# A graph network on one core: the result is turned by VectorE in blocks and added by GpSimd, and floored x1 less its mean is made by ScalarE

## The edit

`ot` is no longer transposed by TensorE. VectorE transposes it in blocks of 32x32 (`xt`), which leaves the blocks themselves where they were. So SyncE copies `x3` within SBUF with its blocks exchanged (`x3b`, 16 transfers for each group), GpSimd adds the two into `x4`, and SyncE stores `x4` with four transfers that put the blocks where they belong. `ot` is now made with the twice and the less one folded in: `nq` gets ln 2 as its bias. `cc` is made by ScalarE as the floor of x1 plus the negated mean `nm1`. `w_raw` shares its room with buffers of the gates. Besides, the order of the instructions in a step is new on every engine, some buffers are taken up one step earlier or later, and some semaphores of the setup are merged.

```diff
+            def swap_blocks(dst, src, sem):
+
                 for b in range(BLOCKS):
+                    for c in range(BLOCKS):
+                        sp.dma_start(dst[c * BLOCK:(c + 1) * BLOCK, :, b * BLOCK:(b + 1) * BLOCK],
+                                     src[b * BLOCK:(b + 1) * BLOCK, :, c * BLOCK:(c + 1) * BLOCK]).then_inc(sem, 16)
...
+                if on[-3]:
+                    sp.wait_ge(S["x3_done"], k - 3)
+                    wait(sp, S["x4_done"], k - 7)
+                    sp.sem_inc(S["tick"], 1)
+                    swap_blocks(x3b[:, s], x3[:, s], x3b_loaded[s])
...
-                    sp.dma_start(out_g[k - 1], x4[:, (s + 1) % 2]).then_inc(x_stored[(s + 1) % 2], 16)
+                    for c in range(BLOCKS):
+                        sp.dma_start(out_s[k - 5][c], x4[c * BLOCK:(c + 1) * BLOCK, q].rearrange("p g (b i) -> p (g b) i", i=BLOCK)).then_inc(x_stored[q], 16)
...
+                if on[-2]:
+                    pool.wait_ge(x3b_loaded[(s + 1) % 4], ((k - 3) // 4 + 1) * 16 * BLOCKS * BLOCKS)
+                    pool.wait_ge(S["xt_done"], k - 2)
+                    if u + p - 2 > 0:
+                        pool.wait_ge(x_stored[q], (u + p - 2) * 16 * BLOCKS)
+                    nc.gpsimd.tensor_tensor(x4[:, q], xt[:], x3b[:, (s + 1) % 4], ALU.add).then_inc(S["x4_done"], 1)
...
-                    nc.scalar.activation(nq[:], ne[:], ACT.Exp, scale=-1.0).then_inc(S["nq_done"], 1)
+                    nc.scalar.activation(nq[:], ne[:], ACT.Exp, bias=ln2[:], scale=-1.0).then_inc(S["nq_done"], 1)
...
+                if on[3]:
+                    act.wait_ge(S["nm1_done"], k + 3)
+                    for g in range(G):
+                        last = nc.scalar.activation(cc[:, g], x1[:, g], ACT.Relu, bias=nm1[:, g:g + 1])
+                    last.then_inc(S["c_done"], 1)
...
+                if on[-3]:
+                    dve.wait_ge(S["ot_done"], k - 3)
+                    wait(dve, S["x4_done"], k - 4)
+                    nc.vector.transpose(xt[:], ot[:]).then_inc(S["xt_done"], 1)
...
-                    nc.vector.scalar_tensor_tensor(x4[:, q], XB, -1.0, x3[:, (s + 1) % 4], ALU.add, ALU.add).then_inc(S["x4_done"], 1)
...
-                    for g in range(G):
-                        last = nc.vector.tensor_scalar(cc[:, g], x1[:, g], mv1[:, g, 0:1], mv1[:, g, 0:1], ALU.max, ALU.subtract)
-                    last.then_inc(S["c_done"], 1)
+                    nc.vector.tensor_scalar(nm1[:], mv1[:, :, 0], -1.0, None, ALU.mult).then_inc(S["nm1_done"], 1)
...
-                if on[0]:
-                    pe.wait_ge(S["ot_done"], k)
-                    transposes(XB, ot).then_inc(S["ot_psum"], 1)
```

More of the change, by code:

```diff
@@ L198, in graph_net @@
         xc_lo = sb("xc_lo", [P, G, P], f32r)
+        with nc.sbuf_tensor("w_raw", [P, N_SPLIT, P], f32) as w_raw:
+            pass
         ge = sb("ge", [P, 2, GP])
@@ L280, in graph_net, with wait @@
         x_stored = (S["x_stored_0"], S["x_stored_1"])
-        def wait(eng, sem, n):
+        x3b_loaded = [S[f"x3b_loaded_{i}"] for i in range(4)]
+        def wait(eng, sem, n, each=1):
             if n > 0:
-                eng.wait_ge(sem, min(n, NG))
+                eng.wait_ge(sem, each * min(n, NG))
         def steps(eng, body):
             def peeled(k):
-                body(k, k // 2, k % 4, {ahead: 1 <= k + ahead <= NG for ahead in range(-3, 6)})
-            for k in range(-4, NG + 4):
+                body(k, k // 2, k % 4, {ahead: 1 <= k + ahead <= NG for ahead in range(-8, 6)})
+            for k in range(-4, NG + 9):
                 peeled(k)
@@ new lines, in body @@
+                if on[-4]:
+                    sp.wait_ge(S["x4_done"], k - 4)
+                    sp.sem_inc(S["tick"], 1)
+                    for c in range(BLOCKS):
+                        sp.dma_start(out_s[k - 5][c], x4[c * BLOCK:(c + 1) * BLOCK, q].rearrange("p g (b i) -> p (g b) i", i=BLOCK)).then_inc(x_stored[q], 16)
+                if on[4]:
+                    wait(sp, S["deg_done"], k + 2)
+                    sp.sem_inc(S["tick"], 1)
+                    sp.dma_start(adj_in[:, q], adj_g[k + 3]).then_inc(adj_loaded[q], 16)
@@ L356, in _ @@
+                if on[3]:
+                    wait(sp, S["adj_t_done"], k + 1)
+                    sp.sem_inc(S["tick"], 1)
+                    for b in range(BLOCKS):
+                        sp.dma_start(adj_b[b * BLOCK:(b + 1) * BLOCK, p].rearrange("p g (c i) -> p (g c) i", i=BLOCK),
+                                     adj_s[k + 2][b]).then_inc(adj_b_loaded[p], 16)
             steps(sp, body)
-            sp.wait_ge(S["x_stored_0"], 16 * NG // 2)
-            sp.wait_ge(S["x_stored_1"], 16 * NG // 2)
+            sp.wait_ge(S["x_stored_0"], 16 * BLOCKS * NG // 2)
@@ L381, in body @@
                 p, q = s % 2, (s + 1) % 2
+                if on[1]:
+                    if k < 2:
+                        wait(pool, S["loads_consts"], N_CONSTS * 16)
+                    pool.wait_ge(S["x2_done"], k + 1)
+                    nc.gpsimd.tensor_tensor(x2b[:], x2[:], b2_bc[:].unsqueeze(1).broadcast_to([P, G, P]),
+                                            ALU.add).then_inc(S["x2b_done"], 1)
+                if k == 0:
+                    constants()
+                if on[1]:
+                    pool.wait_ge(S["pin2_done"], k + 1)
+                    nc.gpsimd.tensor_tensor(rs2[:], pin2[:], neg_half[:, 0:G], ALU.pow).then_inc(S["rs2_done"], 1)
@@ new lines, in body @@
+                if on[2]:
+                    pool.wait_ge(S["cin_done"], k + 2)
+                    nc.gpsimd.tensor_tensor(crs[:, q], cin[:], neg_half[:, 0:8], ALU.pow).then_inc(S["crs_done"], 1)
+                if on[0]:
+                    pool.wait_ge(S["pea_done"], k)
+                    nc.gpsimd.tensor_tensor(he[:], parity(ht[:, q], 0), pe_sb[:, 0], ALU.add).then_inc(S["he_done"], 1)
+                if on[2]:
+                    pool.wait_ge(S["pin1_done"], k + 2)
+                    nc.gpsimd.tensor_tensor(q1[:], pin1[:], neg_half[:, 0:G], ALU.pow).then_inc(S["q1_done"], 1)
@@ L394, in body @@
[L394 to L403, removed]
@@ L476, in body @@
                     nc.scalar.activation(inner(c1), by_parity, ACT.Relu, bias=bnb[:, 0:1], scale=bns[:, 0:1]).then_inc(S["c1_done"], 1)
+                if k == -1:
+                    act.wait_ge(S["w_sum_made"], 1)
+                    nc.scalar.activation(w_hi[:], w_raw[:], ACT.Copy).then_inc(S["weights_hi"], 1)
+                if on[2]:
+                    act.wait_ge(S["pre_done"], k + 2)
+                    nc.scalar.activation(sp_a[:], pre[:], ACT.Abs).then_inc(S["spa_done"], 1)
+                if on[1]:
                     act.wait_ge(S["conv1_done"], k + 1)
@@ L508, in body @@
                     last.then_inc(S["bb_done"], 1)
-                if on[0]:
-                    act.wait_ge(S["gez_done"], k)
-                    nc.scalar.activation(ge[:], ge[:], ACT.Ln, bias=1.0).then_inc(S["gl_done"], 1)
+                if on[1]:
+                    act.wait_ge(S["cs_done"], k + 1)
+                    nc.scalar.activation(cs_hi[:], cs[:], ACT.Copy).then_inc(S["cs_hi_done"], 1)
                 if on[3]:
@@ L517, in body @@
                 if on[0]:
+                    act.wait_ge(S["gez_done"], k)
+                    nc.scalar.activation(ge[:], ge[:], ACT.Ln, bias=1.0).then_inc(S["gl_done"], 1)
                     act.wait_ge(S["gl_done"], k)
@@ L537, in body @@
                     scaled(h2, x2, r2d, nm2, S["h2_done"], ACT.Relu)
+                if on[0]:
+                    act.wait_ge(S["vn_done"], k)
+                    nc.scalar.activation(ne[:], vn[:], ACT.Exp, bias=gb[:, 3:4], scale=-2.0).then_inc(S["ne_done"], 1)
                 if on[1]:
-                    act.wait_ge(S["l_psum"], k + 1)
-                    nc.scalar.activation(dlt[:], DLT, ACT.Copy).then_inc(S["dlt_done"], 1)
                     act.wait_ge(S["r_psum"], k + 1)
@@ L551, in body @@
                     nc.scalar.activation(z2t[:], GR, ACT.Copy).then_inc(S["z2t_done"], 1)
+                if on[3]:
+                    act.wait_ge(S["nmq_done"], k + 3)
+                    scaled(z1, cc, q1, nmq, S["z1_done"])
+                if on[0]:
+                    act.wait_ge(S["ne_done"], k)
+                    nc.scalar.activation(ne[:], ne[:], ACT.Ln, bias=1.0).then_inc(S["nl_done"], 1)
+                if on[1]:
+                    act.wait_ge(S["mp_done"], k + 1)
+                    nc.scalar.activation(msg[:], mp[:, :, 0:P], ACT.Relu).then_inc(S["msg_done"], 1)
+                if on[0]:
+                    act.wait_ge(S["nl_done"], k)
+                    nc.scalar.activation(nq[:], ne[:], ACT.Exp, bias=ln2[:], scale=-1.0).then_inc(S["nq_done"], 1)
+                if on[1]:
+                    act.wait_ge(S["dist_done"], k + 1)
+                    nc.scalar.activation(XB, XB, ACT.Exp, scale=2.0).then_inc(S["ex_done"], 1)
+                if on[3]:
+                    if k < 2:
```

(159 more changed lines are left out.)

407 lines of the change are left out of this document (123 added, 284 removed).

## The computation

```python
h = jnp.maximum(_layernorm(x, axis=-1), 0.0)
x = x + _L0_gnn_ref(h, adj, ...)              # the x1 of the kernel
h = jnp.maximum(_layernorm(x, axis=-1), 0.0)
x = x + _L1_gnn_ref(h, adj, ...)              # x2; begins with a second layer norm, of h
h = jnp.maximum(_layernorm(x, axis=-1), 0.0)
x = x + _L2_gnn_ref(h, adj, ...)              # x3
h = jnp.maximum(_layernorm(x, axis=-1), 0.0)
x = x + _L3_gnn_ref(h, adj, ...)              # convolution over 17 nodes, messages, GRU

# end of _L3_gnn_ref, with x its input h:
r = jax.nn.sigmoid(gi_r + gh_r)
z = jax.nn.sigmoid(gi_z + gh_z)
nn_ = jnp.tanh(gi_n + r * gh_n)
return (1.0 - z) * nn_ + z * x
```

## The kernel as it stood

| | before |
|---|---|
| time, median | 942.4 us |
| profiled execution | 943.33 us, span 939.8 us |
| TensorE busy, matmuls | 880.6 us (94%), 6368 |
| VectorE busy | 848.5 us (90%) |
| ScalarE busy | 801.4 us (85%) |
| GpSimd busy | 351.3 us (37%) |
| DMA packets, mean rate | 120966, 40 GB/s |
| chain that ended last | TensorE 90%, VectorE 4%, ScalarE 3% |

### Its profile

One profiled execution on the slowest core, in us unless ns is written; L12 is line 12 of the kernel. 1 busy time (PEld: TensorE's weight loads), 2 busy tenths in 40 slices (PEclk: granted clock), 3 DMA queues, 4 the chain that ended last, 5 costly groups with the idle time before them and its releaser, 6 DMA issues.

```text
span 939.8 us, 19550 instructions
## 1 busy us (share of the span) xinstructions
PE 880.6 (94%) x6368; PEld 825.1 (88%) x6368; DVE 848.5 (90%) x3282; ACT 801.4 (85%) x1794; POOL 351.3 (37%) x302
## 2 busy tenths in 40 slices
PE   2349999999999999999999999999999999999995
PEld 1348999999999999999999999999999999999984
DVE  4588999999999999999999999999999999999754
ACT  3547999999999999999998999999999999998863
POOL 3233443443434334334443444434434334342210
PEclk9959999999999999999999999999999999999997
DMA  6111111011112110211111011111110111200000
GB/s 168 34 34 35 35 47 46 16 43 45 36 46 47 46 42 17 46 35 46 46 46 46 30 29 46 35 46 46 46 47 14 44 44 37 47 12 13 12 12 23
DMA packets 120966, 37.19 MB, mean 40 GB/s; under 512 B 70048, under 2 KB 120608, under 8 KB 120736
## 3 DMA queue, kind: packets, MB, share of 16 engines
q1 hardware_dynamic: 120864, 35.94, 16.2%
HBM read 27.54 MB, written 8.39 MB: 38 GB/s over the span
## 4 chain that ended last, share of the span: by engine, by line
PE 90%; DVE 4%; ACT 3%; SPq 1%; issue 1%; DMA 1%; POOL 0%; DVEq 0%; ACTq 0%
PE bank_conv L862 12%; PE bank_conv L863 11%; PE bank_conv L864 11%; PE bank_c L855 9%; PE bank_a L855 6%; PE bank_a L849 5%; PE bank_hn L855 3%; PE bank_rb L964 3%; PE bank_in L855 3%; PE bank_rb L855 3%; PE bank_z L862 2%; PE bank_rb L863 2%; PE bank_z L864 2%; PE bank_rb L864 2%; PE bank_rb L862 2%; PE bank_z L863 2%
## 5 line engine op out<-in xcount | busy, mean ns | idle before, releaser
L862 PE MATMUL bank_conv<-c_hi,w_hi 128*128 128x264 f32 (+1 forms) x544 | 161.1, 296 | 1.2 <-DVE c_lo L661 1.2
L863 PE MATMUL bank_conv<-c_lo,w_hi 128*128 128x264 f32 (+1 forms) x544 | 156.1, 287 | 0.0
L864 PE MATMUL bank_conv<-c_hi,w_lo 128*128 128x264 f32 (+1 forms) x544 | 155.8, 286 | 0.0
L862 PEld LDWEIGHTS bank_conv<-c_hi,w_hi 128*128 128x128 f32 x544 | 102.6, 189 | 4.3 <-DVE c_lo L661 1.6
L863 PEld LDWEIGHTS bank_conv<-c_lo,w_hi 128*128 128x128 f32 x544 | 102.4, 188 | 4.2
L385 POOL TENSOR_TENSOR rsd<-pind,neg_half 128x8 f32<-128x8 f32 x32 | 52.4, 1636 | 140.1 <-DVE pind L834 140.1
L864 PEld LDWEIGHTS bank_conv<-c_hi,w_lo 128*128 128x128 f32 x544 | 102.6, 189 | 0.0
L862 PE MATMUL bank_conv<-cs_hi,w_hi 128*128 128x256 f32 x288 | 84.8, 295 | 0.0
L602 DVE BATCH_NORM_STATS2 st<-x 128x6 f32<-128x128 f32 x384 | 83.5, 281 | 1.2
L863 PE MATMUL bank_conv<-cs_lo,w_hi 128*128 128x256 f32 x288 | 82.4, 286 | 0.0
L864 PE MATMUL bank_conv<-cs_hi,w_lo 128*128 128x256 f32 x288 | 82.3, 286 | 0.0
(11 more groups left out here) (209 smaller groups left out, 3078.7 us busy)
## 6 DMA issues: line engine op xcount, KB each, us to landing
x_in<-in_x SPq DMA_DIRECT2D x32, 256.0 KB, 2.9
adj_in<-in_adj SPq DMA_DIRECT2D x32, 256.0 KB, 3.5
adj_b<-in_adj SPq DMA_DIRECT2D x128, 64.0 KB, 3.3
out<-x SPq DMA_DIRECT2D x32, 256.0 KB, 2.3
w_raw<-in_conv_t SPq DMA_DIRECT2D x1, 1088.0 KB, 5.5
w_raw<-in_ih_t SPq DMA_DIRECT2D x1, 384.0 KB, 5.2
w_raw<-in_hh_t SPq DMA_DIRECT2D x1, 192.0 KB, 4.9
b_bc<-in_rows SPq DMA_DIRECT2D x2, 64.0 KB, 3.4
```

Of the source, the lines that this page charges most:

```text
L862: nc.tensor.matmul(dst, w_hi[:, w], hi, start=start, stop=False)
L863: nc.tensor.matmul(dst, w_hi[:, w], lo, start=False, stop=False)
L864: return nc.tensor.matmul(dst, w_lo[:, w], hi, start=False, stop=stop)
```

## Measured

Change in run time: +1.0%.

The kernel after takes 951.95 us (median of 4 runs, 951.87 to 952.05), against 942.18 us of the kernel before timed beside it (4 runs): 1.0102 times as long, 95% interval 1.0084 to 1.0119.

What follows compares the result with a forecast made beforehand. TensorE was taken to set the pace: 942.4 us less 19.7 us for the transposes of `ot`, plus 8 us of new waits for ScalarE, gave 931 us, with a range of 918 to 946.

Steps and rivals of the forecast that it cites:

- That TensorE sets the pace: Steady stretch, 300 to 600 us: TensorE busy 299.96 us, 27.0 us a step, against VectorE 26.0 and ScalarE 24.7.
- The transposes of `ot`: On TensorE: taking them off was to save 19.7 us, 0.62 us a step.
- the sum: Whole kernel: 942.4 - 19.7 + 8 = 931 us, the 8 being new waits of TensorE for ScalarE.
- VectorE was to fall to about 25.1 us a step: VectorE per step: from 26.0 us, losing 1.12 us for `cc`, with a similar-sized block transpose and a small negation.
- GpSimd was to get one more addition: GpSimd per step: one more 128x512 addition, about 1.3 us, on an engine called busy only 11.0 us.
- ScalarE was to rise to 26.0 to 26.3 us: ScalarE per step: from 24.7 us, by four 128x128 activations with bias, nearly the 26.4 us TensorE then needs.
- waits of TensorE for ScalarE: ScalarE in every chain between VectorE and TensorE: some 0.3 us a step given back, 8 to 10 us in all.
- The new order: Instructions of all engines reordered: no price known; only pipeline fill and drain allowed a few us either way.
- The case for the other side: ScalarE, close to full, becomes the pace, idling 1 us a step on VectorE: 27.3 us steps, about 952 us; slower: 0.16.
- Fill and drain: Start and end of the pipeline: may move by a few us either way under the new order.

## Afterwards

### Why the prediction was wrong

The prediction was 931 us, 11 us faster; measured were 951.95 us, 10 us slower.

**The main cause.** In its new order VectorE comes to two operations of 4 elements, `pind` and `pin0`, just as GpSimd adds `he` and `ho` (128x256). Each stands still until GpSimd is done, about 0.5 us in place of 0.17 us in the mean over the kernel. Both lie in a loop that closes every step: gate product on TensorE, `rn` and a full stretch of VectorE to the statistics of x3, `rs3` on GpSimd, `xh3` on ScalarE, transposes on TensorE. The step became 27.21 us, against 27.05 us before. With the two operations moved to places where GpSimd adds nothing, the kernel took 942.4 us and the step 26.88 us; with GpSimd's two additions moved instead and VectorE's order untouched, 944.8 us and 26.83 us. Each timed against the kernel before beside it, these are 8.7 and 8.1 us less than the kernel after, and both runs shortened the 31 steps between the first and the last group by 8.4 to 8.5 us. With the same new result in the old order the step was 26.85 us: in the steady steps the two collisions are all that the new order cost.

The measured 10 us slower is a net sum. Without the collisions the 31 steps were 2.8 us shorter than before, with them 5.7 us longer, and the kernel after adds 1.1 us of fill (up to the first group's x3) and 3.6 us of drain (behind the last group's x3).

Step by step:

- That TensorE sets the pace held for the kernel before and held again, at 26.8 to 26.9 us a step, in the old order and in the new one without the two collisions. It did not hold for the kernel after, where TensorE idled 2.9 us in 300.
- The transposes of `ot`, put at 19.7 us or 0.62 us a step, were mis-sized. The 19.7 us are busy time of pipelined matmuls, which overlap. From start to start the four take 0.43 us, and with them left out, and nothing else removed, the step fell by 0.20 us and the kernel took 935.7 us. So of the 19.7 us that the sum takes off, 6 to 8 us could be had. The Trainium skill, Trainium Kernel Development and Optimization, section "Performance Expectations", calls matmul busy time a bad metric for how close a kernel is to roofline, because matmuls are pipelined. The overlap shows here as 0.60 us busy against 0.43 us from start to start.
- VectorE was to fall to about 25.1 us a step. It was busy 283.65 us in 300, or 25.7 us a step, in part because standing still counts as busy: with the two operations moved it was 25.4 us.
- GpSimd was to get one more addition of about 1.3 us, at only 11 us busy. The size was right (1297 ns), and in the old order, with this addition and all its transfers, the kernel took 938.5 us. But a low busy share was taken to mean that GpSimd costs nobody anything. When it works matters.
- ScalarE was to rise to 26.0 to 26.3 us: 286.32 / 300 x 27.21 = 26.0 us, right. Part of the gain was to come back as waits of TensorE for ScalarE, 0.3 us a step. Such waits came, 2.8 us in ten of them between 300 and 600 us, all for `xh3`, but not for the reason given. ScalarE's load did not make them: with `cc` made in one activation instead of four, ScalarE had 0.4 us a step less to do and the kernel took 951.5 us. They are the end of the loop that VectorE and GpSimd held up, and they went when the two collisions went (one wait of 0.3 us in 300 was left). That the size fits is luck.
- The new order, given no price and only a few us either way at fill and drain, is the step that failed. It is what cost the time: the same new result in the old order took 938.5 us, 13.5 us less than the kernel after, and 8.4 to 8.5 us of the loss are the two collisions. That comparison also leaves `cc` on VectorE, but the run with less work for ScalarE shows that the load of `cc` is not what counts.
- The case for the other side, ScalarE as the pace, a step of 27.3 us and 952 us, came out at the right time for a wrong reason. The pace was a loop through all four engines, held up on VectorE and GpSimd, and no engine was full.
- Fill and drain were to move by a few us, and did: after the last x3 the kernel after needs 45.7 us instead of 42.1. From the start of the last `ot` to the end it is 6.9 us instead of 5.4: the block transpose, GpSimd's addition and four stores take longer than four transposes, one addition and one store. With `pind` and `pin0` moved on VectorE the 31 steps take 2.8 us less than before, but the drain 2.0 us and the fill 1.0 us more: hence 942.4 us, no faster than before.

What stays open: the first of the 31 steps takes 29.4 to 29.9 us in every kernel in the new order and 27.7 to 27.9 us in every kernel in the old one. This, and about 2 us of the drain, were not traced to single waits. The granted clock also falls at places in the drain (0.83 from 910 to 920 us in the kernel after, 1.00 there in the kernel before), and no run separates what that costs.

### What to carry to other kernels

When a change comes with a new order of instructions, the price of the order has to be read too: put the timelines of VectorE and GpSimd side by side and look for short VectorE operations that would start under a GpSimd operation on wide tiles, first of all in the stretch that a loop of waits passes through. When TensorE waits for ScalarE, follow the chain back before blaming ScalarE. Price what is taken off TensorE by the distance from start to start and by what it had covered, not by busy time. A busy share well below full frees no engine from suspicion: the loop that closes a step can be longer than any engine's work.

### What the runs showed of the hardware

- VectorE's `tensor_scalar` on 128x4 stood still behind GpSimd's addition on 128x256 to within 0.02 us of its end in the step shown (mean over the kernel 503 and 476 ns, against 154 to 166 ns in the runs where they do not meet). GpSimd's power on 128x4 slowed from 1.02 to 1.39 us when it started under a VectorE operation with two SBUF inputs.
- GpSimd's powers on small tiles held VectorE up in none of the places seen. In the kernel after, while GpSimd's `q1` (128x4) ran from 466.23 to 467.25 us, a `tensor_scalar` on 128x4 started at 466.91 and took 0.17 us. The Trainium skill, SBUF — State Buffer, section "Who interferes with whom", says that the second engine blocks for the whole instruction. Here the measurement differs and decides: that held for GpSimd's additions on 128x256, not for this power on 4 columns.
- 512 more transfers of 16 KB and a doubled number of packets (DMA share 0.27 instead of 0.17) did not lengthen a step: 26.85 us in the old order with them and 26.85 us in the old order without them and without the transposes of `ot`.
